# Six shared-expert units moved behind the last routed block, paddings written ahead of the first row loads, SyncE's run-time checks removed

### What is the reference?

```python
def _ffn(xn, rw, W1, W2):
    ms = jnp.mean(xn * xn, axis=-1, keepdims=True)
    h = xn * jax.lax.rsqrt(ms + RMS_EPS) * rw
    return jax.nn.silu(h @ W1) @ W2

gates = jax.nn.softmax(xf @ router_w, axis=-1)
top_v, top_i = jax.lax.top_k(gates, TOP_K)                 # TOP_K = 2
masked = jnp.zeros_like(gates).at[jnp.arange(N)[:, None], top_i].set(top_v)
masked = masked / (masked.sum(axis=-1, keepdims=True) + EPS)
routed = jax.vmap(lambda rw_, W1_, W2_: _ffn(xf, rw_, W1_, W2_))(rms_w, w1, w2)
routed_out = jnp.einsum('end,ne->nd', routed, masked)
shared = jax.vmap(lambda rw_, W1_, W2_: _ffn(xf, rw_, W1_, W2_))(rms_w_s, w1_s, w2_s).sum(0)
return x + (routed_out + shared).reshape(B, T, D)
```

### What was edited?

Of the twelve units in the loop six remain, one for each turn. The other six run behind the last block of the loop, with banks of PSUM that the blocks have left, and VectorE adds them in two instructions (four units, then two) ahead of the results that were left for the end. SyncE writes nine paddings (before: ten, five of them after the first eight row loads) ahead of the first row loads, and ScalarE five in place of four. SyncE reads places without a run-time check of their bounds.

```diff
-    SH_FIRST, SH_FILL, SH_LOOP = 18, 2, 2
+    SH_FIRST, SH_FILL, SH_LOOP, SH_TAIL = 18, 2, 1, 6
     SH_BASE = SH_FIRST + SH_FILL
+    SH_LAST = SH_BASE + SH_LOOP * LOOPS
-    SP_PADS, PADS_FIRST = E - 4, 5
+    SP_PADS = E - 5
...
+        def tail_in(u_):
+            return (6, 2, 3)[(u_ - SH_LAST) % 3]
+
+        def tail_out(u_):
+            return (7, 0)[(u_ - SH_LAST) // 4]
...
-            def write_pads(e, n):
-                _, ends = nc.values_load_multi_w_load_instructions(
-                    ptab[0:1, e:e + n], engines=[mybir.EngineType.SP], min_val=0, max_val=(NULL - 1) * P)
-                for r in ends:
-                    sp.dma_start(xs_dram.ap()[bass.ds(r, P), :], xinit[:]).then_inc(pads_out, 16)
-
-            write_pads(0, PADS_FIRST)
+            _, ends = nc.values_load_multi_w_load_instructions(
+                ptab[0:1, 0:SP_PADS], engines=[mybir.EngineType.SP], min_val=0, max_val=(NULL - 1) * P,
+                skip_runtime_bounds_check_because="a count of routes added to a region's start lies in the region")
+            for r in ends:
+                sp.dma_start(xs_dram.ap()[bass.ds(r, P), :], xinit[:]).then_inc(pads_out, 16)
...
                 _, places = nc.values_load_multi_w_load_instructions(
-                    btab[0:1, first:first + n], engines=[mybir.EngineType.SP], min_val=0, max_val=NULL)
+                    btab[0:1, first:first + n], engines=[mybir.EngineType.SP], min_val=0, max_val=NULL,
+                    skip_runtime_bounds_check_because="VectorE bounds every entry by the number of the spare block")
...
             for t_ in range(0, UNROLL, 4):
                 load_rows(t_)
-                if t_ == 4:
-                    write_pads(PADS_FIRST, SP_PADS - PADS_FIRST)
...
+            last_row = pool.to_reg(ROUTES - 1)
             pool.wait_ge(pads_out, 16 * (E + 1))
             pool.wait_ge(rows_late, 16 * 2 * TILES * (CH - SURE))
             g_.sem_inc(all_in, 1)
-            last_row = pool.to_reg(ROUTES - 1)
...
+            def add_tail(u_, n):
+                dve.wait_ge(so_ps, u_ + n)
+                v.tensor_tensor(x_sb[:, u_:u_ + n], bank[tail_out(u_)][:, 0:P * n].rearrange("p (i d) -> p i d", i=n),
+                                x_sb[:, u_:u_ + n], ALU.add).then_inc(so_added, n)
...
-                elif q >= STEP - 1 and q % 3 == 2:
-                    add_looped(SH_BASE + (q - STEP + 1) // 3)
+                elif q >= STEP - 1 and (q - STEP + 1) % STEP == 0 and (q - STEP + 1) // STEP < LOOPS:
+                    add_looped(SH_BASE + (q - STEP + 1) // STEP)
...
-            dve.wait_ge(so_added, NT)
+            add_tail(SH_LAST, 4)
+            add_tail(SH_LAST + 4, SH_TAIL - 4)
             for n in range(summed, 2 * CH):
                 add_results(n // 2, n % 2)
...
-                e = SP_PADS + u_ - WOVEN - 2
+                e = SP_PADS + u_ - WOVEN - 1
...
-                    if p % 3 == 0:
-                        act.wait_ge(so_ps, it * SH_LOOP + (SH_BASE + p // 3 - 1))
-                        silu_shared(it * SH_LOOP + (SH_BASE + p // 3), p // 3)
+                    if p == 0:
+                        act.wait_ge(so_ps, it * SH_LOOP + SH_BASE)
+                        silu_shared(it * SH_LOOP + SH_BASE, 0)
+            for u_ in range(SH_LAST, NT):
+                act.wait_ge(sh_ps, u_ + 1)
+                act.wait_ge(so_ps, max(SH_LAST, u_ - 2))
+                a.activation(half[u_ % 3].rearrange("p e m -> p (e m)"), bank[tail_in(u_)][:], ACT.Silu).then_inc(sh_ready, 1)
...
-                    if p % 3 == 0:
-                        shared_in_loop(it * SH_LOOP + (SH_BASE + p // 3))
-                    if p % 3 == 1:
-                        pe.wait_ge(so_added, it * SH_LOOP + (SH_BASE + p // 3))
-                        shared_out_loop(it * SH_LOOP + (SH_BASE + p // 3), p // 3)
+                    if p == 0:
+                        shared_in_loop(it * SH_LOOP + SH_BASE)
+                    if p == 1:
+                        pe.wait_ge(so_added, it * SH_LOOP + SH_BASE)
+                        shared_out_loop(it * SH_LOOP + SH_BASE, 0)
+
+            def tail_unit_in(u_):
+                pe.wait_ge(sh_ready, max(SH_LAST, u_ - 2))
+                for e in range(ES * HC):
+                    last = mm(bank[tail_in(u_)][:, P * e:P * e + P], w1_sb[:, E + e // HC, P * (e % HC):P * (e % HC) + P],
+                              h0T[:, P * u_:P * u_ + P], start=True, stop=True)
+                last.then_inc(sh_ps, 1)
+
+            def tail_unit_out(u_):
+                pe.wait_ge(sh_ready, u_ + 1)
+                at = P * ((u_ - SH_LAST) % 4)
+                for e in range(ES * HC):
+                    last = mm(bank[tail_out(u_)][:, at:at + D], half[u_ % 3][:, e, :],
+                              w2_sb[:, E + e // HC, e % HC, :], start=(e == 0), stop=(e == ES * HC - 1))
+                last.then_inc(so_ps, 1)
+
+            pe.wait_ge(xt_ready, PAIRS + 2 + 2)
+            pe.wait_ge(act_ready, PAIRS + 1 + 2)
+            pe.wait_ge(so_added, SH_LAST)
+            tail_unit_in(SH_LAST)
+            for u_ in range(SH_LAST, NT):
+                if u_ + 1 < NT:
+                    tail_unit_in(u_ + 1)
+                tail_unit_out(u_)
```

More of the change, by code:

```diff
@@ L91, in build_kernel @@
     HALF = NC // 2
-    assert SH_BASE + SH_LOOP * LOOPS == NT
+    assert SH_LAST + SH_TAIL == NT
     assert (NBLK - STEP) % UNROLL == 0 and (B, L, D, N) == (2, 2048, 128, 32) and (E, ES, HID) == (14, 2, 256)
```

### What does the profiler show before the change?

One profiled execution on the slowest core, in us unless ns is written; L12 is line 12 of the kernel. 1 busy time (PEld: TensorE's weight loads), 2 busy tenths in 40 slices (PEclk: granted clock), 3 DMA queues, 4 the chain that ended last, 5 costly groups with the idle time before them and its releaser, 6 DMA issues.

```text
span 323.7 us, 9066 instructions
## 1 busy us (share of the span) xinstructions
PE 259.8 (80%) x2812; PEld 237.0 (73%) x2812; DVE 223.0 (69%) x842; ACT 167.5 (52%) x326; POOL 176.1 (54%) x234
## 2 busy tenths in 40 slices
PE   1894466783698769999998798889999999999930
PEld 0893464672586457889877687779989998999930
DVE  6999999679942388677778754334565766876682
ACT  1567436369677385666876463334434443444410
POOL 2589300000066004777777777577767777777770
PEclk9999585589799995999999979999999999999995
DMA  5892009679992000111111135332434475556372
GB/s 134 204 400 106 0 21 265 172 192 305 318 305 70 0 0 27 50 53 49 59 50 50 60 101 136 102 91 84 116 92 104 151 208 160 152 166 191 88 182 81
DMA packets 54742, 41.24 MB, mean 127 GB/s; under 512 B 6151, under 2 KB 50076, under 8 KB 54192
## 3 DMA queue, kind: packets, MB, share of 16 engines
q1 hardware_dynamic: 47712, 31.15, 34.4%
q0 software_dynamic: 4544, 8.44, 7.8%
q10 hardware_dynamic: 2448, 1.20, 1.5%
HBM read 28.70 MB, written 12.98 MB: 129 GB/s over the span
## 4 chain that ended last, share of the span: by engine, by line
PE 51%; DVE 16%; DMA 9%; ACT 8%; SPq 7%; issue 6%; DVEq 1%; ACTq 0%; POOLq 0%
PE bank L1632 8%; PE bank L1643 8%; PE bank L1548 4%; PE bank L1535 3%; PE bank L1611 3%; DVE u L756 3%; PE bank L1604 2%; PE bank L1437 2%; PE bank L1483 2%; PE bank L1509 2%; PE bank L1623 2%; DMA area<-kp_dram 2%; PE bank L1475 2%; DVE stats L711 2%; PE bank L1476 2%
## 5 line engine op out<-in xcount | busy, mean ns | idle before, releaser
L650 POOL DMA_INDIRECT y_dram<-u x78 | 78.7, 1009 | 29.4 <-issue 21.7
L640 POOL DMA_INDIRECT xs_dram<-area x64 | 63.1, 986 | 40.0 <-issue 38.5
L1008 DVE COPY v<-v 128x512 f32 x84 | 35.8, 432 | 21.6 <-issue 21.0
L1632 PE MATMUL bank<-xn,v 128*128 128x128 f32 x320 | 42.6, 276 | 0.0
L1643 PE MATMUL bank<-v,xn 128*128 128x128 f32 x312 | 41.2, 275 | 0.0
L1632 PEld LDWEIGHTS bank<-xn,v 128*128 128x128 f32 x320 | 38.9, 192 | 0.4
L1643 PEld LDWEIGHTS bank<-v,xn 128*128 128x128 f32 x312 | 38.0, 192 | 0.0
L1304 ACT ACTIVATE xn<-bank 128x512 f32<-128x512 f32 x40 | 23.9, 597 | 18.5 <-PE bank L1632 18.5
L1299 ACT COPY xn<-bank 128x256 f32<-128x256 f32 x41 | 15.2, 371 | 30.5 <-PE bank L1623 27.7
L1025 DVE COPY u<-area 128x2 uint32<-128x2 uint32 x39 | 8.4, 216 | 24.6 <-PE bank L1643 24.6
L614 POOL TENSOR_TENSOR x_sb<-x_sb,outb_bc 128x1024 f32<-128x1024 f32 x4 | 9.4, 2382 | 20.7 <-DVE x_sb L832 20.7
(11 more groups left out here) (297 smaller groups left out, 618.9 us busy)
## 6 DMA issues: line engine op xcount, KB each, us to landing
area<-kp_dram SPq DMA_DIRECT2D x12, 512.0 KB, 6.6
area<-xs_dram SPq DMA_DIRECT2D x78, 64.5 KB, 1.8
area<-y_dram SPq DMA_DIRECT2D x8, 512.0 KB, 3.9
x_sb<-in_L_attn_x SPq DMA_DIRECT2D x4, 512.0 KB, 7.8
area<-ab_dram SPq DMA_DIRECT2D x2, 1024.0 KB, 6.2
xn<-ab_dram SPq DMA_DIRECT2D x2, 1024.0 KB, 10.8
xn<-kp_dram SPq DMA_DIRECT2D x4, 512.0 KB, 6.5
out_x<-x_sb SPq DMA_DIRECT2D x8, 256.0 KB
```

Source lines behind the costliest of these rows:

```text
L640: pool.indirect_dma_start(out=xs_dram.ap(), out_offset=bass.IndirectOffsetOnAxis(ap=pos[:, k, i:i + 1], axis=0), in_=hx[:, i, k, :], in_of ...
L650: pool.indirect_dma_start(out=y_dram.ap(), out_offset=bass.IndirectOffsetOnAxis(ap=ybi[:, z:z + 1].bitcast(U32), axis=0), in_=yb[:, z, :], ...
L1008: v.tensor_copy(wc[:, z % STEP], v1_flat.rearrange("p (w m) -> p w m", w=2)[:, :, bass.ds(r, HID)]).then_inc(wc_ready, 1)
L1632: last = mm(bank[2 + p % 2][:, HID * j + P * c:HID * j + P * c + P], wc[:, (2 * p + j) % STEP, 1, P * c:P * c + P], xsT[:, p % 3, P * j:P ...
```

### What were the times without the change?

| what | before |
|---|---|
| time, median of 3 runs | 324.9 us (323.02 to 326.68) |
| the profiled execution's own time | 325.44 us |
| its span in the trace | 323.7 us |
| granted TensorE clock, mean over the span | 0.919 |
| PE busy | 259.8 us (80%) |
| DVE busy | 223.0 us (69%) |
| ACT busy | 167.5 us (52%) |
| POOL busy | 176.1 us (54%) |
| instructions | 9066 |

### What happened to the run time?

The kernel now needs 0.81% less time.

| | median of 20 runs | lowest to highest |
|---|---|---|
| before | 325.15 us | 322.13 to 332.06 us |
| after | 322.45 us | 319.17 to 327.61 us |

The ratio is 0.9919, with a 95% interval of 0.9895 to 0.9943: the change makes the kernel 0.8% faster, some 2.6 us. The medians are of all executions, and every ratio here leaves out those more than 1.5% above the fastest of their kernel, so that the two can differ a little. The profiled execution of after took 325.38 us, 2.9 us more than the median of its runs, so its trace is read for order and waits, and its lengths don't stand for the usual execution; its span is 322.9 us.

A forecast was written before the change was run, and what follows sets the result against it. GpSimd's sends were taken as the bound: the send before the last load moves from 309.17 to 307 to 308, then landing 2.64, load 4.38, sums 2.35 us and the store; 2 us off gives 322.7 us, range 319.0 to 326.2.

The forecast's parts named there:

- which GpSimd's pace hides: Start of the routed blocks: SyncE's checks and the order of paddings bring row loads forward, but GpSimd's pace hides this.
- moving the units off TensorE's loop gives 1 to 3 us: TensorE's loop loses 10.7 us of matmuls by six units moved behind it; the kernel gains 1 to 3 us, likely 2.
- GpSimd sets the pace, with about 1 us to give: Routed blocks: GpSimd, sending one block at a time, is nearly full; it had nothing to send for only some 1.1 us.
- the moved units fit beside the last sends: Kernel's end: units end near 311, their sums and the previous chunk's by about 314, just when the last load comes in.
- earlier paddings let GpSimd begin some tenths sooner: Start of GpSimd's sends: paddings written earlier may let it begin some tenths of a us sooner.

### Why was the prediction right in its number and wrong in its reason?

The prediction was 322.7 us and the measured median is 322.45 us, but the gain did not come from where it was forecast. That the number fits is luck.

**The main cause of the measured gain is that SyncE's run-time checks on places are gone, above all those ahead of the first row loads.** With these checks taken away and nothing else the kernel took 320.94 us against 324.98 us beside it, ratio 0.9873 (0.9820 to 0.9927). With the paddings ahead and all checks kept the ratio was 1.0034; with the checks gone at the paddings and the first twelve row loads it was 0.9903, with those behind gone 0.9969. A check is two instructions and takes 0.25 us for each place. Before, twelve of them (3.0 us) and five for paddings (1.25 us) stood ahead of the third group of row loads. Without them TensorE turned the fifth pair of blocks 16.1 us after VectorE wrote the table of places, before 19.0 us.

**The step that failed** is the sentence that SyncE's checks and paddings only bring row loads forward at the start, "which GpSimd's pace hides". The premise was right and the conclusion the wrong way round. GpSimd's 78 sends, at 1.01 us on average and 0.30 us of issue each, fill nearly all of the stage, so a late first send, or a time without a block, has little room to be made up later. With paddings and checks changed and the units in the loop it had a block for every send, and the 73 steps to the 74th send took 96.9 us; before they took 98.2 us behind a start that came 2.3 us later after the table (19.0 against 16.7 us).

**That moving the units off TensorE's loop gives 1 to 3 us** was wrong. With the units moved and nothing else the kernel took 326.06 us against 325.19 us, ratio 1.0031 (0.9999 to 1.0062). The whole change has 0.9919 (0.9895 to 0.9943), paddings and checks without the move 0.9858 (0.9816 to 0.9899): the move doesn't add to the gain, and on these medians it takes some 2 us back (322.45 against 320.49 us), though the intervals just touch. Leaving the six units out of the change brings 2.45 us.

**That GpSimd sets the pace, with about 1 us to give**, was right for what TensorE's loop can bring. With the six units left out altogether, 10.7 us of matmuls, the kernel took 320.00 us, next to 320.49 us for paddings and checks with all units in the loop. With GpSimd sending only half the rows of each block on top of that, and the results loaded from the input, it fell by another 4.0 us, to 316.03 us.

**That the moved units fit beside the last sends** held in part. In the trace of the change the last eight sums began near 315.6, just when the last load, issued at 311.09, could be in, going by the 4.46 us between load and sums in the kernel before. With the change's sums in another order the units ended at 308.6 us and the last sums still waited 1.66 us for their load. With the units moved alone they ended at 319.6 us, and the last sums began about 4.5 us later than their load allowed, in an execution 3.7 us above its median.

**That earlier paddings let GpSimd begin some tenths sooner** was too small and too simple. With the checks gone, they moved the first send from 4.9 to 3.1 us after the start of GpSimd's last scatter. With the checks kept, from 4.4 to 3.5 us, they made the kernel no faster (1.0034): nine checked paddings push the first row loads from 3.0 to 6.6 us after the table, and the first send then waits for its block.

So the number came out because two errors cancelled: a gain of some 4.6 us from paddings and checks that was taken for nothing, and a move of units that was taken for a gain of 2 us and, on the medians, costs about as much.

**What stays open.** The traces of before and of the kernel with the checks alone differ by only 1.8 us (323.7 and 321.9 us of span), of the 4.1 us in the medians; that profiled execution took 323.59 us, 2.7 us over the median of its seven runs. Of the 1.8 us, the 73 steps between sends account for 1.0 (98.2 to 97.2 us). Where the rest lies is not located, so the way from the checks to the whole gain is in part argued. The stage ahead of the table differs in little but the paddings, and yet the table was written anywhere from 188.5 to 194.5 us. Part of this goes with TensorE's clock, as VectorE waits there for a product of TensorE: from 188 to 190 us it was granted at 0.60 in before and 1.00 in the change. Single traces can thus differ by more than the checks are worth, and the argument rests on the medians and their intervals. What the moved units cost is not settled either. Part of it lies outside the trace: the time less the span is 1.7 us on average in before and in every kernel without the moved units, and 2.3 us in the change, 2.0 us with the units alone, 2.2 us with the sums reordered. No run shows what this is.

### What carries over to other kernels?

An engine that is busy through a whole stage doesn't hide a late start, it keeps it: look at what feeds its first items, down to the register instructions of the queue that issues their loads. Taking work off another engine there brought nothing that could be measured: without 10.7 us of matmuls the kernel took 320.00 us, and with them in the loop 320.49 us. And test the parts of a change one by one, also when its total comes out as forecast.

### What did the runs show of the hardware?

TensorE's granted clock fell to half behind a wait for rows at the start of the stage. In the profile of after, by windows of 2 us (columns: window, length, busy time of PE, PEld, DVE, ACT and POOL, granted clock, DMA share, GB/s):

```profile
196.00:198.00 2.00, 0.02 (x1) 0.00 (x0) 0.42 (x1) 0.00 (x0) 1.70 (x2) 1.00 0.97 186
198.00:200.00 2.00, 0.73 (x4) 0.55 (x5) 0.00 (x0) 0.37 (x1) 1.39 (x3) 0.71 0.70 137
200.00:202.00 2.00, 2.00 (x11) 2.00 (x10) 0.00 (x0) 0.37 (x1) 1.67 (x2) 0.50 0.75 163
202.00:204.00 2.00, 2.00 (x12) 2.00 (x11) 0.00 (x0) 0.86 (x2) 1.41 (x2) 0.50 0.29 97
```

TensorE did next to nothing from 196 to 198 us, and the clock was then at 0.50 (1.2 GHz) from 200 to 204, so that the fifth pair came 21.8 us after the table although the checks were gone. The same fall was seen with paddings alone and with checks gone only in later groups, behind waits of 3.3 and 3.0 us for rows, and not where the first rows came in time (checks alone, paddings and checks). In the kernel before, the clock stayed at 1.00 from 208 to 214 us around its wait of 2.11 us. A late load can thus cost more than its wait.

An indirect send of 64 rows took GpSimd 0.90 us and one of 128 rows 0.97 us: most of GpSimd's time is in the send, not in its rows. The 74th send landed 2.13 to 2.64 us after its start with 128 rows, in the traces whose chain of waits passes through it, and 1.63 us after it with 64 rows. The Trainium skill, page "DMA: Bandwidth & Descriptors", section "Anatomy of one DMA — SWDGE (gpsimd) path", gives such a DMA a fixed cost of about 2.0 us, most of it the receipt of the written data; the whole sends agree with that figure in size, and the half send lies below it.
